# Re-ordering one attention and gating kernel: key parts, softmax, transposes, banks and small copies put in other places

## The chip, the cores and the metric

The kernel runs on the 8 cores of one Trainium2 chip; each core takes 2 of the 16 batches and none talks to another. The metric is the device time of the slowest core, in microseconds (us), as a median of repeated runs. A core has the engines TensorE (PE in the profile, PEld for its weight loads), VectorE (DVE), ScalarE (ACT), GpSimd (POOL) and SyncE (SP, which only issues transfers). Each works through its own list of instructions in order and waits on semaphores where it needs another's result.

## The reference

Two layers, each added to its input. The first is attention of 16 heads from the second sequence to the first, plus one weight for each position's own key; the second is a gated mixture of causal averages.

```python
q = (seq2 + b_self) @ Wq + bq;  k = concat(seq1 + b_prev, seq2 + b_self) @ Wk + bk
v = concat(seq1, seq2) @ Wv + bv
score = concat(where(mask, q @ k_prev.T * SCALE, -inf), (q * k_self).sum(-1) * SCALE)
w = softmax(score);  attn = w[:-1] @ v_prev + w[-1] * v_self
x1 = x + attn @ Wo + bo
ctx = causal_ema(x1);  wg = sigmoid(concat(x1, ctx) @ Wg.T + bg);  gated = x1 * wg
mod = 0.5 + sigmoid(gelu(x1 @ Wn1.T + bn1) @ Wn2.T + bn2)        # 16 modulators
temporal = sum_d causal_ema(gated * mod[d], tau[d]) * softmax(blend)[d]
gate = sigmoid(temporal @ Wtemp.T + btemp);  soma = gelu(x1 @ Wsoma.T + bsoma)
out = x1 + layernorm((soma * gate) @ Wout.T) * gamma + beta
```

Shapes: x and the second sequence are 16 x 256 x 256 in float32, 16 heads of 16 columns, 16 averages.

## The kernel before

Every engine's program is written out by hand, in five functions (`@block.tensor`, `scalar`, `vector`, `gpsimd`, `sync`). The order of the calls is the order in which an engine works. Semaphores order the engines among themselves; a list called `uses` names, for each of the eight PSUM banks (`m_bank`, `s_bank`, `o_bank` and `x_bank`, two of each), who writes it in turn and what must be done before the next one may.

Projections. q and k are needed with more than bf16's precision, so each is split into three bf16 parts: high (made by ScalarE, `high`), middle (`middle_q`, `middle_k` on VectorE at L974 and a copy on ScalarE, L748) and low. The parts go by transfers (`stack_parts`) into `q_stack` and `k_stack`, where a head's product of 97 rows gives a score of high precision.

The maxima loop (`for n in range(B * H + LAG)`, from L668 on TensorE). Step n has `max_scores` for head n (L473, 0 to 15 are batch 0, 16 to 31 batch 1): its product goes to one of the two `m_bank`s, and VectorE takes each row's maximum (`maximum`, L1011). 14 steps later `scores` (L493) makes the same scores transposed for head s = n - 14, with the row's maximum subtracted: three more rows of `q_stack` hold it. ScalarE makes their exponentials (`weights`, L793). The maxima reach `q_stack` in this way, for eight heads at a time: VectorE splits them (`top_parts`, L1020 to L1033), TensorE transposes them (`top_rows`, L482), ScalarE copies them out and issues a transfer (`top_copy`, L776 and L780). Score 0, 8, 16 and 24 each wait for such a transfer. Between the two kinds of product stand quarters of other products (keys and values of both batches, L389), the products of exponentials and values (`values`, L506), and in two steps three products on a constant tile (`keep_warm`, L418). VectorE's loop also holds `middle_k(1)`, `self_products(1)` and, ahead of it, `blend_softmax` (L1229 to L1234).

After the loop. `sums_natural` transposes the sums, VectorE divides (`normalised`, L1043 to L1052, with POOL's product `self_pv`, L1381), `attended` transposes (L413), ScalarE copies (`attention_t`, L803), `attention_out` multiplies by wo (L380), `first_residual` adds x and the bias `bias_o` (L1060). `bias_o` is bo + bv @ wo, which TensorE makes in `output_bias` in step 23. Then come, for each batch, `hidden`, `modulators`, `input_gate` (its tanh is `gate` on ScalarE, L840; `gated_of` is L1094), `gated_natural`, `near` 0 to 7 (L571; the products with gated are L1104 and L1112, POOL adds them up at L1400), `far` and `blended` (states, L1122), `soma_of`, `from_states` (L594), `x1_natural` and its sum with beta (`second_residual`, L1135), `output_gate`, `out_rows` (L616) and the norm (`centre`, L1150 to L1159, and `normed`, L1168). The work of batch 1 stands between that of batch 0.

## Time and profile before

| what | us |
|---|---|
| runs before | 116.43, 116.71, 119.3; median 116.71 |
| the profiled execution | 116.6 |
| its span on the slowest core (core 3) | 114.8 |
| spans of the eight cores | 113.8 to 114.8 |
| busy: PE, PEld, DVE, ACT, POOL | 99.7, 70.5, 81.6, 52.9, 46.0 |

The span runs from a core's first instruction to its last, and the time of the execution has 1.8 us around it. Busy shares are means over stages that have different limits, so they don't tell what a change in one stage is worth. The chain that ended last, followed back from the end, shows at each moment which engine or transfer the end was waiting for. A timeline lists an engine's instructions with start and length; where the engine stood idle before one, the row ends with how long and with whose work ended it.

### The profile page before, as it was taken

The numbers are of one execution on the slowest core, as the hardware profiler recorded it, in microseconds if no ns is written. First come the engines' busy times: TensorE is split into PE (matmuls) and PEld (weight loads), VectorE is DVE, ScalarE is ACT, GpSimd is POOL, SyncE is SP. The second block draws the span as 40 slices with busy tenths as digits, with TensorE's granted clock in tenths as the row PEclk, the third lists the DMA queues.
The fourth block names the chain that finished last, engine by engine and source line by source line (L and its number), as shares of the span: only waits on it lengthen the run. The fifth ranks groups of instructions, "written<-read, shape, count | busy, mean of one in ns | idle before, by whom it ended". The sixth has DMA issues, their size and how long they took to land.

```text
span 114.8 us, 1968 instructions; the slowest of 8 cores (113.8 to 114.8 us)
## 1 busy us (share of the span) xinstructions
PE 99.7 (87%) x687; PEld 70.5 (61%) x687; DVE 81.6 (71%) x189; ACT 52.9 (46%) x106; POOL 46.0 (40%) x66
## 2 busy tenths in 40 slices
PE   4958798979799697999999999979999999799820
PEld 2315776667488364444386566857778988699610
DVE  2476888799997964979279891638986277637981
ACT  4936659724236827677677545265121222020300
POOL 6568874277300300000098800035565918450220
PEclk9999999999999999999999999999999999999996
DMA  4798479969823800000000000000000000000022
GB/s 36 135 318 251 58 202 241 223 237 204 218 60 131 241 0 7 0 4 6 0 4 0 0 6 0 0 0 0 0 3 0 0 9 0 0 0 0 0 91 91
DMA packets 7190, 7.96 MB, mean 69 GB/s; under 512 B 1557, under 2 KB 5415, under 8 KB 7181
## 3 DMA queue, kind: packets, MB, share of 16 engines
q1 hardware_dynamic: 6721, 7.35, 25.8%
q0 software_dynamic: 352, 0.45, 1.8%
q8 instruction: 5, 0.08, 0.3%
q10 hardware_dynamic: 108, 0.05, 0.2%
q14 instruction: 4, 0.03, 0.1%
HBM read 4.04 MB, written 0.52 MB: 40 GB/s over the span
## 4 chain that ended last, share of the span: by engine, by line
PE 39%; DVE 25%; issue 11%; DMA 8%; ACT 6%; POOL 5%; POOLq 1%; SPq 1%; DVEq 0%
DVE row_max L1011 6%; PE o_bank L506 6%; PE x_bank L380 5%; DMA x2t<-in_x2t 5%; PE s_bank L493 4%; PE o_bank L380 4%; POOL qk_room L1400 4%; DMA q_stack<-top_t 4%; PE m_bank L551 3%; PE m_bank L473 2%; DVE x_bits L955 2%; PE x_bank L389 2%; DVE qf L1069 2%; ACT probs L793 2%; PE s_bank L380 2%
## 5 line engine op out<-in xcount | busy, mean ns | idle before, releaser
L1011 DVE TENSOR_REDUCE row_max<-m_bank 128x2 f32<-128x512 f32 x32 | 21.0, 688 | 4.5 <-PE m_bank L473 4.1
L793 ACT ACTIVATE probs<-s_bank 128x512 f32<-128x512 f32 x29 | 16.9, 599 | 6.9 <-PE s_bank L493 6.0
L473 PE MATMUL m_bank<-k_stack,q_stack 97*128 97x256 bf16 x64 | 12.4, 275 | 1.5 <-DVE row_max L1011 1.4
L493 PE MATMUL s_bank<-q_stack,k_stack 100*128 100x256 bf16 x58 | 10.8, 276 | 1.4 <-ACT probs L793 1.0
L506 PE MATMUL o_bank<-probs,v_ones 128*32 128x256 f32 x128 | 10.0, 390 | 0.0
L1391 POOL TENSOR_TENSOR state_in<-far_in,mod_n 128x512 f32<-128x512 f32 (+1 forms) x4 | 4.6, 1166 | 10.9 <-DVE mod_n L1083 10.9
L418 PE MATMUL o_bank<-warm 128*128 128x512 bf16 x17 | 6.7, 567 | 2.6 <-DVE warm L1177 1.4
L1400 POOL TENSOR_TENSOR qk_room<-qk_room 128x448 f32<-128x448 f32 (+2 forms) x6 | 5.6, 934 | 7.1 <-DVE qk_room L1112 6.9
L493 PEld LDWEIGHTS s_bank<-q_stack,k_stack 100*128 100x128 bf16 x58 | 4.1, 99 | 6.6 <-ACT probs L793 3.0
L1409 POOL TENSOR_SCALAR soma_room<-blend,pow_col 128x256 f32<-128x256 f32 x2 | 0.9, 477 | 17.9 <-DVE blend L1240 17.9
L473 PEld LDWEIGHTS m_bank<-k_stack,q_stack 97*128 97x128 bf16 x64 | 4.9, 99 | 4.7 <-DVE row_max L1011 3.3
L1400 POOL TENSOR_TENSOR qk_room<-qk_room,v_self 128x384 f32<-128x384 f32 (+3 forms) x8 | 6.0, 746 | 2.6 <-DVE v_self L1112 1.4
L418 PEld LDWEIGHTS o_bank<-warm 128*128 128x128 bf16 x17 | 2.2, 136 | 6.6 <-issue 3.3
L1381 POOL TENSOR_TENSOR self_pv<-v_self,self_p 128x512 f32<-128x512 f32 x2 | 2.1, 1055 | 8.2 <-issue 8.2
L506 PEld LDWEIGHTS o_bank<-probs,v_ones 128*32 128x32 f32 x128 | 2.6, 108 | 3.3 <-issue 2.7
L1404 POOL TENSOR_TENSOR rstd<-var_eps,minus_half 128x2 f32<-128x2 f32 x2 | 1.4, 711 | 7.8 <-DVE var_eps L1155 7.8
L389 PE MATMUL x_bank<-wv_rest,x_top 128*128 128x256 f32 x12 | 4.4, 365 | 0.0
L1094 DVE SCALAR_TENSOR_TENSOR kf<-qf,x1t 128x512 f32<-128x512 f32 x2 | 1.6, 825 | 3.5 <-ACT qf L840 3.5
L1069 DVE TENSOR_TENSOR_SCAN qf<-sp_u,x1t 128x256 f32<-128x256 f32 x4 | 3.9, 1026 | 0.0
L738 ACT ACTIVATE x_top<-x_bits 128x516 fp32r<-128x516 f32 x4 | 2.5, 634 | 2.8 <-DVE x_bits L955 2.8
L799 ACT ACTIVATE o_t<-o_bank 128x512 f32<-128x512 f32 x4 | 2.4, 596 | 3.0 <-PE o_bank L506 2.2
L389 PE MATMUL s_bank<-x_rest,wk_top 128*128 128x258 f32 (+1 forms) x8 | 2.4, 302 | 1.3 <-DVE x_rest L960 1.1
(290 smaller groups left out, 276.6 us busy)
## 6 DMA issues: line engine op xcount, KB each, us to landing
q_stack<-qk_room SPq DMA_DIRECT2D x12, 128.0 KB, 3.7
k_stack<-qk_room SPq DMA_DIRECT2D x9, 128.0 KB, 2.7
x2t<-in_x2t SPq DMA_DIRECT2D x2, 258.0 KB, 6.2
xt<-in_xt SPq DMA_DIRECT2D x2, 258.0 KB, 6.8
wg<-in_wg SPq DMA_DIRECT2D x1, 512.0 KB
out<-result SPq DMA_DIRECT2D x4, 128.0 KB, 1.8
k_stack<-qk_room POOLq DMA_DIRECT2D x3, 128.0 KB, 4.0
soma_room<-in_wq SPq DMA_DIRECT2D x1, 256.0 KB, 5.0
```

The source lines that it names most:

```text
L380: ins = mm(dst, lhs(k), rhs(k), start=(k == (kbs[0] if first is None else first)), stop=(k == (kbs[-1] if last_of is None else last_of)))
L389: last = mm(dst, x(k), y(k), start=(k == 0 and i == 0), stop=(k == NB - 1 and i == 2))
L418: mm(dst[:, :], warm[:, 0:P], warm[:, :], start=True, stop=True)
L473: last = mm(dst[:, T * t:T * t + T], q_stack[b][rows, slot(h), blk(t)], k_stack[b][rows, slot(h), :], start=True, stop=True)
L493: last = mm(dst[:, T * k:T * k + T], k_stack[b][rows, slot(h), blk(k)], q_stack[b][rows, slot(h), :], start=True, stop=True)
L506: last = mm(dst[32 * j:32 * j + 32, T * (g % 2):T * (g % 2) + T], v_ones[b][:, k, h, :], probs[:, h % 8, k, :], start=(k == 0), stop=(k == ...
L551: last = mm(dst[:, T * e:T * e + T], wg[:, k, blk(e)], x1t[b][:, k, :] if k < NB else ctx_t[:, k - NB, :], start=(k == 0), stop=(k == 2 * ...
L793: fn(probs[:, h % 8, :, :], halves(bank_of[f"a{h}", b]), ACT.Exp, scale=SCALE).then_inc(probs_ready.sem, 1)
L1011: v.reduce_max(row_max[b][:, :, h], halves(bank_of[f"m{h}", b]), AX.X).then_inc(max_ready.sem, 1)
L1069: last = v.tensor_tensor_scan(ctx_t[:, c, :], sp_u[:, 0:1].to_broadcast([P, T]), x1t[b][:, c, :], 0.0, ALU.mult, ALU.add)
L1391: last = g.tensor_tensor(state_in[:, lo:hi, :], far_in[:, lo:hi, :], mod_n[:, k, :].unsqueeze(1).to_broadcast([P, hi - lo, D]), ALU.mult)
L1400: g.tensor_tensor(rows, rows, near_p[n % len(near_p)][:, :, 0:CH - n], ALU.add).then_inc(near_added.sem, 1)
```

## The change

- VectorE: `blend_softmax` moves from ahead of the maxima to behind maximum 20; `middle_k(1)` from behind maximum 1 to ahead of maximum 0; ScalarE makes the high parts of k for batch 1 right behind those of q.
- TensorE: `top_rows(0, 0)` stands behind the product of maximum 10 (it stood ahead of it), `top_rows(0, 1)` ahead of the product of maximum 19 (it stood behind that step's other products); the two groups of three `keep_warm` in the loop go.
- ScalarE: `self_weights(0)`, on which POOL's `self_pv` waits, moves from behind exponential 2 to behind the tops' copy at exponential 5.
- bv: ScalarE adds it in `attention_t`, which becomes two halves; `output_bias`, `bias_o` and VectorE's addition go; `attention_out` takes the halves as they come, and `first_residual` adds bo.
- Banks: `far` and `near` 2 and 3 change places in the list of banks' uses, as do `x1n` and the first gate of batch 1.
- `gated_natural(0)` stands ahead of `attention_out(1)`; ScalarE's gate tanh of batch 0 ahead of `modulators(0)`, and VectorE's `gated_of(0)` too; `x1_natural(1)` behind `output_gate(1)`, and `second_residual(1)` behind `mixed_of(1)`.

```diff
-            later += [(f"near{n}", near_prod, n + 1) for n in range(2)]
+            later += [(f"near{n}", near_prod, n + 1) for n in range(4)]
             later += [("far0", states_ready, 1), ("far1", states_ready, 2)]
-            later += [(f"near{n}", near_prod, n + 1) for n in range(2, CH)]
+            later += [(f"near{n}", near_prod, n + 1) for n in range(4, CH)]
             later += soma_use if b else []
-            later += [("yt", temporal_ready, 1), ("x1n", x1_beta_ready, 1)]
-            later += [("gate0", gate_t_ready, 1)] if b else [("gate", gate_t_ready, NB)]
+            later += [("yt", temporal_ready, 1)]
+            later += [("gate0", gate_t_ready, 1), ("x1n", x1_beta_ready, 1)] if b else [
+                ("x1n", x1_beta_ready, 1), ("gate", gate_t_ready, NB)]
...
             def attention_out(b):
-                wait(pe, attn_t_ready, b, 1)
-                projected("wo", pe_wo, b, wo, attn_t)
+                pe.wait_ge(loaded_rest, LOADED_REST)
+                dst = bank("wo", b)
+                for e in range(NB):
+                    for k in range(NB):
+                        if e == 0:
+                            wait(pe, attn_t_ready, b, k + 1)
+                        last = mm(dst[:, T * e:T * e + T], wo[:, k, blk(e)], attn_t[:, k, :], start=(k == 0),
+                                  stop=(k == NB - 1))
+                last.then_inc(pe_wo.sem, 1)
...
-            after_score = {5: [lambda: top_rows(0, 1)], 12: [lambda: top_rows(1, 0)],
+            after_score = {12: [lambda: top_rows(1, 0)],
                            20: [lambda: top_rows(1, 1)], 21: [blend_rows], 22: [lambda: sums_natural(0)],
-                           23: [output_bias], 25: [lambda: attended(0)], 27: [lambda: attention_out(0)],
+                           25: [lambda: attended(0)], 27: [lambda: attention_out(0)],
                            29: [lambda: hidden(0)]}
...
                     scores(s // H, s % H)
+                    if s == 5:
+                        top_rows(0, 1)
                 if n < B * H:
                     max_scores(n // H, n % H)
+                    if n == 10:
+                        top_rows(0, 0)
...
-                    if n in (3, 7):
-                        wait(pe, q_ready, 1, 1)
-                        for _ in range(3):
-                            keep_warm(s_bank[0])
-                    if n == 9:
-                        top_rows(0, 0)
...
             attended(1)
+            gated_natural(0)
             attention_out(1)
-            gated_natural(0)
...
-            x1_natural(1)
             out_rows(0)
             output_gate(1)
+            x1_natural(1)
             out_rows(1)
...
                 wait(act, pe_at, b, 1)
-                fn(attn_t[:, :, :], halves(bank_of["at", b]), ACT.Copy).then_inc(attn_t_ready.sem, 1)
+                for e in range(NB):
+                    fn(attn_t[:, e, :], halves(bank_of["at", b])[:, e, :], ACT.Identity, bias=col("bv", e))\
+                        .then_inc(attn_t_ready.sem, 1)
...
             high(q_part, "q", pe_q, q_high, bias_q, 1)
+            high(k_part, "k", pe_k, k_high, bias_kp, 1)
             self_scores(0)
             part_copy(q_part[1][1], q_res, q_res_made, q_mid, 1)
             whole_q(1)
-            high(k_part, "k", pe_k, k_high, bias_kp, 1)
...
-                if h == 2:
-                    self_weights(0)
                 if h == 5:
                     top_copy(0, 1)
+                    self_weights(0)
...
             hidden(0)
+            gate(gate_g, "wg", pe_wg, gate_g_ready, 0, 0)
             modulators(0)
             attention_t(1)
-            gate(gate_g, "wg", pe_wg, gate_g_ready, 0, 0)
...
             middle_q(1)
-            blend_softmax()
+            middle_k(1)
             for n in range(B * H):
                 maximum(n // H, n % H)
-                if n == 1:
-                    middle_k(1)
+                if n == 20:
+                    blend_softmax()
...
             normalised(1)
+            gated_of(0)
             modulators(0)
-            gated_of(0)
...
             mixed_of(0)
-            second_residual(1)
             averages(1)
             centre(0)
             mixed_of(1)
+            second_residual(1)
             normed(0)
```

How that moves the instructions. First VectorE, at the start of the maxima loop; `self_pv` and `attn` are here the rooms of the middle parts of q and k of batch 1, `row_max` is a head's maximum.

```order
 L974 SCALAR_TENSOR_TENSOR self_pv<-s_bank,bias_q,qk_room 128x256 x2
-L1229 TENSOR_REDUCE blend_s<-blend_t 128x2
-L1230 RECIPROCAL blend_s<-blend_s 128x2
-L1231 TENSOR_SCALAR blend_s<-blend_s 128x2
-L1232 TENSOR_TENSOR blend_t<-blend_t,blend_s 128x32
-L1234 COPY blend<-blend_t 128x256
-L1011 TENSOR_REDUCE row_max<-m_bank 128x2 x2
 L974 SCALAR_TENSOR_TENSOR attn<-s_bank,bias_kp,qk_room 128x256 x2
-L1011 TENSOR_REDUCE row_max<-m_bank 128x2 x4
+L1011 TENSOR_REDUCE row_max<-m_bank 128x2 x6
 L1005 SCALAR_TENSOR_TENSOR self_prod<-o_bank,bias_ks,qf 128x256 x2
 L1011 TENSOR_REDUCE row_max<-m_bank 128x2 x2
```

The five steps of the softmax are gone from here (they stand behind maximum 20), and the k parts follow the q parts directly, with six maxima behind them instead of two ahead and four behind.

Then TensorE in step 19 of the loop, before: score 5, maximum 19, a quarter of values, products of exponentials and values, and at the end the second tops' transposes (`top_part`).

```order
L493 MATMUL s_bank<-q_stack,k_stack 128x256 x2
L473 MATMUL m_bank<-k_stack,q_stack 128x256 x2
L389 MATMUL x_bank<-wv_rest,x_top 128x256
L389 MATMUL x_bank<-wv_top,x_rest 128x256
L389 MATMUL x_bank<-wv_top,x_top 128x256
L506 MATMUL o_bank<-probs,v_ones 32x256 x4
L482 MATMUL x_bank<-ident_b,top_part 24x128 x2
```

The same step in the change:

```order
L494 MATMUL s_bank<-q_stack,k_stack 128x256 x2
L483 MATMUL x_bank<-ident_b,top_part 24x128 x2
L474 MATMUL m_bank<-k_stack,q_stack 128x256 x2
L390 MATMUL x_bank<-wv_rest,x_top 128x256
L390 MATMUL x_bank<-wv_top,x_rest 128x256
L390 MATMUL x_bank<-wv_top,x_top 128x256
L507 MATMUL o_bank<-probs,v_ones 32x256 x4
```

The transposes went ahead of the product of maximum 19, on which VectorE's next maximum waits; the lines are one higher since a line was added above.

Last VectorE near the end, from the mixture of batch 0 to the second norm: `xt` is here the room of x1 + beta of batch 1, `x2t` that of the centred rows.

```order
 L1143 SCALAR_TENSOR_TENSOR mixed<-gate_room,soma_room 128x256 x2
-L1135 TENSOR_TENSOR xt<-s_bank,gamma_beta 128x2x256
 L1130 TENSOR_TENSOR temporal<-qk_room,s_bank 128x512
 L1150 BN_STATS stats<-x_bank 128x6
...
 L1159 SCALAR_TENSOR_TENSOR x2t<-m_bank,mean_var,gamma_beta 128x256
 L1143 SCALAR_TENSOR_TENSOR mixed<-x_bits 128x256 x2
+L1135 TENSOR_TENSOR xt<-o_bank,gamma_beta 128x2x256
 L1168 SCALAR_TENSOR_TENSOR result<-x2t,rstd 128x256 x2
 L1150 BN_STATS stats<-o_bank 128x6
```

The sum with beta moved from ahead of the last averages to between batch 1's mixture and batch 0's result.

## Rows read from the trace of the kernel before

**Rows 1.** Chain that ended last, 20 to 32 us: start, length, engine, tile, line.

```profile
20.74 0.88 DVE self_pv L974 x2
...
22.38 1.31 DVE blend L1234
...
25.00 0.78 DVE attn L974 x2
25.78 2.39 DVE row_max L1011 x4
...
28.86 1.29 DVE row_max L1011 x2
...
31.38 0.09 DVE top_part L1031
```

**Rows 2.** TensorE's timeline, 22 to 46 us: start, length, line, tiles, idle before.

```profile
22.45 0.38 PE L473 MATMUL m_bank<-k_stack,q_stack 97*128 97x256 bf16 x2
...
31.72 0.28 PE L482 MATMUL x_bank<-ident_b,top_part 128*24 128x128 bf16 x2 [0.77 <-DVE top_part L1033]
...
35.09 0.40 PE L493 MATMUL s_bank<-q_stack,k_stack 100*128 100x256 bf16 x2
...
40.20 0.39 PE L473 MATMUL m_bank<-k_stack,q_stack 97*128 97x256 bf16 x2 [0.69 <-DVE row_max L1011]
...
44.28 0.39 PE L493 MATMUL s_bank<-q_stack,k_stack 100*128 100x256 bf16 x2 [0.30 <-DMA q_stack<-top_t]
...
45.37 0.39 PE L493 MATMUL s_bank<-q_stack,k_stack 100*128 100x256 bf16 x2 [0.47 <-ACT probs L793]
```

**Rows 3.** TensorE's timeline, 58 to 100 us.

```profile
58.49 0.95 PE L380 MATMUL x_bank<-cols,wo 128*128 128x1 f32 x8
...
76.89 1.99 PE L380 MATMUL o_bank<-qk_room,wo 128*128 128x256 f32 x8 [0.69 <-ACT qk_room L803]
...
99.02 0.64 PE L571 MATMUL s_bank<-mod_stack,near_w 96*128 96x128 f32 x4 [0.61 <-DVE qk_room L1122]
```

**Rows 4.** ScalarE's timeline, 14 to 77 us.

```profile
14.17 0.47 ACT L756 ACTIVATE qk_room<-s_bank,bias_kp 128x256 bf16<-128x256 f32 x1
...
19.82 0.82 ACT L756 ACTIVATE qk_room<-s_bank,bias_q 128x256 bf16<-128x256 f32 x2
...
32.45 1.18 ACTq L780 DMA_DIRECT2D q_stack<-top_t  x1
...
76.23 0.60 ACT L803 ACTIVATE qk_room<-o_bank 128x512 f32<-128x512 f32 x1 [0.29 <-PE o_bank L413]
```

**Rows 5.** The chain that ended last, 38 to 104 us.

```profile
38.48 0.87 DVE top_part L1031
...
42.05 2.19 DMA q_stack<-top_t
...
59.47 1.01 DVE attn L1052
...
103.42 0.46 PE s_bank L413 x4
```

**Rows 6.** Stretches: length, five engines' busy time, PE's clock, DMA share, GB/s.

```profile
31.00:31.50 0.50, 0.00 (x0) 0.00 (x0) 0.47 (x3) 0.00 (x0) 0.00 (x0) 1.00 0.81 223
...
32.00:32.50 0.50, 0.50 (x6) 0.47 (x5) 0.41 (x2) 0.37 (x1) 0.00 (x0) 1.00 0.45 139
```

**Rows 7.** DMA issues: tiles, queue, count, KB each, us from issue to landing.

```profile
k_stack<-mask_rows POOLq DMA_DIRECT2D x2, 8.0 KB, 3.9
```

**Rows 8.** POOL's timeline, 34 to 46 us.

```profile
38.25 1.06 POOL L1381 TENSOR_TENSOR self_pv<-v_self,self_p 128x512 f32<-128x512 f32 x1 [8.24 <-issue]
```

**Rows 9.** VectorE's timeline, 103 to 110 us.

```profile
103.90 0.69 DVE L1135 TENSOR_TENSOR xt<-s_bank,gamma_beta 128x512 f32<-128x512 f32 x1 [2.53 <-PE s_bank L413]
...
108.20 0.88 DVE L1168 SCALAR_TENSOR_TENSOR result<-x2t,rstd 128x256 f32<-128x256 f32 x2
...
109.37 0.43 DVE L1150 BATCH_NORM_STATS2 stats<-o_bank 128x6 f32<-128x256 f32 x1 [0.29 <-PE o_bank L616]
```

More of the change, by code:

```diff
@@ L43 @@
 NPARTS = 3
-DVE_TAUS, DVE_LOG, DVE_SOFT, DVE_EXP, DVE_BLEND, DVE_NEAR, DVE_DONE = 2, 3, 8, 10, 15, 16, 18
+DVE_TAUS, DVE_LOG, DVE_SOFT, DVE_EXP, DVE_BLEND, DVE_NEAR, DVE_DONE = 2, 3, 8, 10, 15, 16, 17
 ACT_EXP = 7
@@ L85, in pair @@
             return [sem(f"{name}{b}") for b in range(B)]
-        counts = {"pe_max": H, "pe_top": 2, "pe_score": H, "pe_av": 4, "pe_on": 2, "pe_near": CH, "pe_far": 2, "pe_out": 2, "top_t_ready": 2, "probs_ready": H, "o_ready": 2, "max_ready": H, "top_chain": 12, "num_chain": 5, "mod_chain": 3, "near_prod": CH, "states_ready": 2, "norm_chain": 7, "pe_gate": NB, "gate_t_ready": NB, "mixed_ready": NB, "result_ready": NB, "near_added": CH - 1, "pe_q": NB, "pe_k": NB,
+        counts = {"pe_max": H, "pe_top": 2, "pe_score": H, "pe_av": 4, "pe_on": 2, "pe_near": CH, "pe_far": 2, "pe_out": 2, "top_t_ready": 2, "probs_ready": H, "o_ready": 2, "max_ready": H, "top_chain": 12, "num_chain": 5, "mod_chain": 3, "near_prod": CH, "states_ready": 2, "norm_chain": 7, "pe_gate": NB, "gate_t_ready": NB, "mixed_ready": NB, "result_ready": NB, "near_added": CH - 1, "attn_t_ready": NB, "pe_q": NB, "pe_k": NB,
                   "q_high": NB, "k_high": NB, "q_res_made": NB, "k_res_made": NB}
@@ L112, in build @@
         head_of = sb("head_of", [P, H // NB])
-        bias_q, bias_kp, bias_ks, bias_o = (sb(n, [P, NB]) for n in ("bias_q", "bias_kp", "bias_ks", "bias_o"))
+        bias_q, bias_kp, bias_ks = (sb(n, [P, NB]) for n in ("bias_q", "bias_kp", "bias_ks"))
         half_b = sb("half_b", [P, 5])
@@ L254, in build @@
                  ("top1", 1, x_bank[0], (top_t_ready, 1, 2)),
-                 ("blend", 0, x_bank[1], (set_up, 0, DVE_NEAR)), ("bias_o", 0, x_bank[0], (set_up, 0, DVE_DONE))]
+                 ("blend", 0, x_bank[1], (set_up, 0, DVE_NEAR))]
         for b, four in ((0, m_bank + x_bank[::-1]), (1, s_bank + o_bank)):
-            later = [("on0", num_chain, 2), ("on1", num_chain, 4), ("at", attn_t_ready, 1), ("wo", x1_ready, 1),
+            later = [("on0", num_chain, 2), ("on1", num_chain, 4), ("at", attn_t_ready, NB), ("wo", x1_ready, 1),
                      ("h1", hid_ready, 1)]
@@ L627, in blend_rows @@
                 last.then_inc(set_pe, 1)
-            def output_bias():
-                pe.wait_ge(loaded_rest, LOADED_REST)
-                dst = bank("bias_o", 0)
-                for e in range(NB):
-                    last = product(dst[:, e:e + 1], lambda k: wo[:, k, blk(e)], lambda k: col("bv", k), range(NB))
-                last.then_inc(set_pe, 1)
             pe.wait_ge(set_dve, 1)
@@ L1060, in first_residual @@
                     last = v.scalar_tensor_tensor(x1t[b][:, c, :], halves(bank_of["wo", b])[:, c, :],
-                                                  bias_o[:, c:c + 1], xt[b][:, c, :], ALU.add, ALU.add)
+                                                  col("bo", c), xt[b][:, c, :], ALU.add, ALU.add)
                 last.then_inc(x1_ready.sem, 1)
@@ L1271, in _ @@
             normalised(0)
-            dve.wait_ge(set_pe, 2)
             dve.wait_ge(loaded_rest, LOADED_REST)
-            step(v.tensor_tensor(bias_o[:, :], bank_of["bias_o", 0][:, 0:NB], cols[:, COLS["bo"]:COLS["bo"] + 2],
-                                 ALU.add))
             step(v.tensor_scalar(wout[:, :, :], wout[:, :, :], 0.5, None, ALU.mult))
```

## The prediction

> **What bounds the kernel now.** I read the spans of the cores first (113.8 to 114.8 us, at a mean clock of 0.99 or more, so one core tells for all), then the chain that ended last, then the timeline of each engine around the places that the diff touches. The profiled execution took 116.6 us: a span of 114.8 and 1.8 around it. No single engine sets the end. Up to 20.7 us loading and splitting do; from there to about 32 us VectorE does, with the 32 maxima; from about 32 us on TensorE's instruction order does, with short waits in it. So each edit is priced at the place where it stands. "Maximum n" and "score n" are the steps of head n, counted over both batches (0 to 31).
>
> The reader should see three things. VectorE's queue between 20.7 and 30.2 us has next to no idle time, and holds two pieces that are no maxima: the blend softmax, whose copy alone takes 1.31 us, and the k parts, 0.78 us [rows 1]. TensorE meanwhile waits for it, or fills its slots with products on a constant tile. Later, at maximum 19 and scores 8 and 9, TensorE stands still for a maximum, for a transfer of the tops and for an exponential in turn [rows 2], and towards the end it stands still for VectorE [rows 3].
>
> **Step 1, the start of the maxima loop: 1.7 us.** VectorE is free at 21.62 (20.74 + 0.88). Before, the softmax fills it until 23.7, two maxima follow, and the k parts come at 25.00 [rows 1]. In the change the k parts come at once: ScalarE forms their high half right behind the q half (which starts at 19.82; a pair takes 0.82, so 21.4 for the k pair) [rows 4]. VectorE is then free at 22.4, but maximum 0 has its product only at 22.45 + 0.38 [rows 2], so it starts at 22.9. Six maxima at 0.60 (2.39 for four) give 26.5; the self product (25.78 + 2.39 = 28.17 to 28.86, 0.69) gives 27.2; two more maxima (1.29) give 28.45, against 28.86 + 1.29 = 30.15 now [rows 1]. The saving is 1.7. TensorE has 0.60 of work a head here, which is as much as VectorE, so the two run level; if each handover costs 0.05, 0.3 is lost. The fillers cost nothing and save nothing once VectorE sets the pace.
>
> **Step 2, to score 0: 1.8 us, less 0.3.** The first tops' transposes start 1.57 after that end now (31.72) [rows 2], so at 30.0; maximum 10's product goes ahead of them and no longer delays VectorE. Score 0 comes 3.37 after the transposes now (35.09) [rows 2]; with that product out of the stretch I take 3.2, so 33.25, 1.84 sooner. But score 0 also needs the tops in q_stack. ScalarE issues that transfer 0.73 after the transposes begin (32.45) [rows 4], so at 30.75. The same transfer in a quiet stretch takes 2.19 [rows 5], so it lands at 32.95 and waits for nothing. The new place is not quiet: batch 1's stacks still use 0.81 of the DMA engines at 31 us and end near 32.5 [rows 6]. The nearest small transfer beside such traffic (8 KB, the mask rows) took 3.9 [rows 7]; by that row the tops land at 34.65 and score 0 is 1.4 late. The delay lies between 0 and 1.4; I take 0.3, near the quiet end, since the traffic ends before the transfer's second half, and the old place began as the traffic ended and had no wait. SyncE's loads of the last weights wait for the same transfer and start as much sooner; nothing needs them before soma.
> The Trainium skill ("DMA: Bandwidth & Descriptors", section "Queues, rings and completion order") has each DMA engine take turns between the queues that have work, packet by packet, so that a small transfer of ScalarE's queue is not held behind all of SyncE's. By that rule the delay would be about 0 and the whole sum 0.3 better; by the row of 3.9 it would be 1.1 worse.
>
> **Step 3, score 0 to score 9: 1.2 us more.** Maximum 19's product starts 5.11 after score 0 (40.20) and waits for VectorE [rows 2], where a cast of 16 columns took 0.87 instead of the 0.09 of its twin [rows 1, 5], because POOL's self_pv product ran from 38.25 for 1.06 [rows 8]. Score 0's exponentials come first now and self_p after the second tops, so POOL runs later and the cast is short again: 0.78 less. TensorE's own order, with the second transposes ahead of maximum 19, then sets 4.4: the gain is 2.55. From there to score 8 it is 4.08 now, of which 0.45 from start to start is the wait for the tops' transfer (44.28; the row shows 0.30 of it as idle) and 0.2 the transposes [rows 2]; both go, the transfer being issued 0.2 after exponential 5 and landing 0.4 ahead: 3.2. Score 9 (45.37) waits for exponential 8 as now [rows 2], and the value copy that ScalarE makes before it takes 0.2 back: **3.0** at score 9, less the 0.3.
> The moved softmax stands behind maximum 20, where TensorE's order sets the pace, not VectorE. It takes 0.8 and its copy, which may be as long as now, POOL's self_pv being close by: 0.8 to 2.1 [rows 1]. Queued behind it are maxima 21 and 22. TensorE needs 21 only for product 23, two heads on, and a head takes over 1 us here (44.28 to 45.37) [rows 2]: the cost is 0, at most 0.5. The readers of the softmax and of self_pv come behind score 21 only.
>
> **Step 4, bv in the copy: 0.** The eight small products of bv with wo (0.8 to the next start, from 58.49) go [rows 3], with one VectorE add. Behind them stands `attended(0)`, which needs attn, ready at 59.47 + 1.01 = 60.48 [rows 5], and starts right then: TensorE reaches it sooner and waits, and score 24 between them waits for the last tops anyway. Cover gone, it would give up to 0.8. The copy becomes two half copies with a bias: a pair of that size takes 0.82, one alone 0.47, the whole copy 0.60 [rows 4]. In batch 0 two steps of TensorE stand between the copy and the product, so nothing is late.
>
> **Step 5, around 76 us: 0.15 us.** attention_out(1) starts at 76.89 after 0.69 of waiting for the copy [rows 3]. Now the gated transposes (0.46, as such four take) [rows 5] fill the wait, as the gate's tanh is made before the modulators' and VectorE forms gated first; and the product starts with the first half, 0.13 sooner. Behind it stands hidden(1), which waits for VectorE's x1 after that product, so only the 0.15 passes, not the 0.46. The range is 0 to 0.46. The new banks let near 2 and 3 go without waiting for products 0 and 1; there TensorE waits for nothing now: 0.
>
> **Step 6, the end: 0.6 us.** For batch 1, near 4 and 5 no longer need states 0 and 1. TensorE waits at 99.02 with four small steps to go, 0.2 each [rows 3]; three of them now go before, and soma follows 0.4 sooner. The x1 transposes (103.42, 0.46) [rows 5] move behind the gate products, so out_rows(0) and with it VectorE's first norm come 0.86 sooner. But the add of beta (0.69), which stood in a wait at 103.90, now stands on VectorE between mixed(1) and the first result (108.20, 0.88) [rows 9]. Mixed(1) ends at 107.4, so the second norm's first instruction comes at 108.8 instead of 109.37 [rows 9]: 0.6. Without that add it would be 0.86; if TensorE were late, 0.3.
>
> **The sum.** 3.0 - 0.3 + 0.15 + 0.6 = 3.45, from 116.6 to 113.15. The median of the runs shown is 0.1 higher than the profiled one: **113.2 us**, 3% less.
>
> **Rivals.** (a) The tops' first transfer is held by the stacks: 1.4 instead of 0.3 at score 0. The traffic speaks for it [rows 6, 7], the quick landing at the old place against it. Gain 2.35: 114.3. (b) In the loop VectorE and TensorE, now level, lose at each handover: 0.05 for each of the 32 maxima is 1.6, the gain 1.9, the time 114.8. Against it: the chain's maxima ran at 0.60 with both engines full [rows 1]. (c) The end on the other side: without fillers TensorE idles more between 27 and 32 us (about 0.65 at heads 8 and 10) and its granted clock falls from 2.4 to 1.2 GHz. From 3.5 us of full-speed work done at the low level on, the gain is gone; if the 8 us from 27 to 35 ran so, some 6 us of work would double, and the time would be 119. Against it: the stretch with TensorE idle for the whole of 31.0 to 31.5 us stood at clock 1.00 [rows 6].
> The Trainium skill ("TensorE: Matmul & The Clock Gate", section "Part 1: The HAM clock gate") lets the clock follow how busy the array has lately been, which is the rule behind (c); the row above shows no fall after such a pause.
> (d) The products of bv count after all, and the beta add hides: 0.8 more: 112.4.
>
> **How the numbers follow.** Forecast 0.58, (a) 0.18, (b) 0.12, (c) 0.05, (d) 0.07. The time is the forecast's. The range takes in the forecast, (a), (d) and the edge of (b): 112.3 to 114.8. 2%, about what a measurement can tell, is 2.33 us: below 114.4 is faster. Half of (a) counts as faster: 0.58 + 0.09 + 0.07 = 0.74; the other half and (b) are the same: 0.21; (c) is slower: 0.05.
>
> **What would show it.** Maximum 7 ends 1.7 sooner and no softmax stands before it; the k parts follow the q parts at once; score 0 starts at 33.2 to 33.6, or waits for the tops' transfer to 34.6; the cast behind maximum 16 takes about 0.1; score 9 is 2.7 sooner; `attended(0)` is preceded by a wait of some 0.8 for attn; attention_out(1) starts 0.15 sooner relative to its transposes; the stretch from batch 1's near 4 to the second norm is 0.6 shorter. Wrong it would be if the granted clock fell below 1.00 between 27 and 40 us, if score 0 waited, or if maximum 16 waited for batch 1's stacks, which land near 32.5 against a need at 35.1.

## The result and the profile after

The changed kernel is faster: the ratio of its time to that of the kernel before is 0.968 (95% interval 0.965 to 0.971), and in a second comparison (below) 0.970 (0.968 to 0.972). Its profiled execution took 112.64 us (span 110.8 and 1.8 around it) against 116.6; the forecast was 113.2. The median of its four runs, 113.97, contains two in which cores of one die ran at a lower clock, which the ratio leaves out.

The top of the page for the changed kernel (busy times, the clock row, the chain):

```profile
span 110.8 us, 1939 instructions; the slowest of 8 cores (110.4 to 110.8 us)
PE 97.9 (88%) x673; PEld 69.3 (63%) x673; DVE 77.9 (70%) x188; ACT 52.7 (48%) x108; POOL 45.6 (41%) x66
...
PEclk9999999999999999999999999999999999999997
...
PE 51%; DVE 20%; issue 10%; POOL 6%; DMA 5%; ACT 3%; POOLq 1%; SPq 1%; DVEq 0%; ACTq 0%
```

TensorE is busy for 1.8 us less than before and VectorE for 3.7. Of VectorE's part 2.9 lies in three instructions that took longer before, each beside a product of POOL's: the softmax's copy (1.30, here 0.29), the cast behind maximum 16 (0.94, here 0.17) and the first cut of an input (1.58, here 0.43). So "busy" holds waiting too, here VectorE's waiting for POOL.

That cut has nothing to do with the change, and its part must come off first. The q parts on VectorE start at 20.74 before [rows 1] and at 20.14 here, though nothing that was changed stands ahead of them. In the kernel before, VectorE and POOL show:

```profile
6.83 1.58 DVE L955 TENSOR_SCALAR x_bits<-x2t 128x516 int32<-128x516 int32 x1 [0.17 <-DMA x2t<-in_x2t]
```

```profile
6.83 1.30 POOL L1340 TENSOR_TENSOR wq_rest<-soma_room,o_t 128x512 fp32r<-128x512 f32 x1 [2.00 <-DVE o_t L955]
```

In the changed kernel VectorE shows:

```profile
7.42 0.43 DVE L955 TENSOR_SCALAR x_bits<-x2t 128x516 int32<-128x516 int32 x1 [1.73 <-DMA x2t<-in_x2t]
```

The input x2t landed sooner before, but wq landed later (VectorE's first cut of it starts at 6.24 there and at 5.26 here), so POOL's product with wq began together with the cut of x2t, which ended 0.28 behind it. In the kernel before the cut overlaps that product on six of the eight cores; there it takes 0.52 to 1.58 and ends 0.28 or 0.29 behind the product, and on the other two it takes 0.43. On the profiled core it ends at 8.41, against 7.85 in the changed kernel: 0.56 of the 0.60. So 0.60 is added to the times after, and of the 4.0 between the spans (114.8 and 110.8) the change made 3.4.

VectorE's timeline in the changed kernel, loop and end:

```profile
20.14 0.88 DVE L974 SCALAR_TENSOR_TENSOR self_pv<-s_bank,bias_q,qk_room 128x256 f32<-128x256 f32 x2 [0.76 <-ACT qk_room L755]
20.94 0.86 DVE L974 SCALAR_TENSOR_TENSOR attn<-s_bank,bias_kp,qk_room 128x256 f32<-128x256 f32 x2
22.08 3.68 DVE L1011 TENSOR_REDUCE row_max<-m_bank 128x2 f32<-128x512 f32 x6 [0.28 <-PE m_bank L474]
25.68 0.87 DVE L1005 SCALAR_TENSOR_TENSOR self_prod<-o_bank,bias_ks,qf 128x256 f32<-128x256 f32 x2
26.46 1.28 DVE L1011 TENSOR_REDUCE row_max<-m_bank 128x2 f32<-128x512 f32 x2
...
35.89 0.17 DVE L1031 CAST top_part<-top_res 128x16 bf16<-128x16 f32 x1
...
40.51 0.29 DVE L1234 COPY blend<-blend_t 128x256 f32<-128x256 f32 x1
...
104.05 0.69 DVE L1135 TENSOR_TENSOR xt<-o_bank,gamma_beta 128x512 f32<-128x512 f32 x1
104.65 0.88 DVE L1168 SCALAR_TENSOR_TENSOR result<-x2t,rstd 128x256 f32<-128x256 f32 x2
105.44 0.43 DVE L1150 BATCH_NORM_STATS2 stats<-o_bank 128x6 f32<-128x256 f32 x1
```

They answer to [rows 1] and [rows 9]. The k parts follow the q parts, no softmax stands before maximum 0, and six maxima run at 0.60 without a gap. Maximum 7 ends at 27.74, or 28.34 with the offset, against 30.15. The cast behind maximum 16 takes 0.17 as a row. The softmax's copy takes 0.29 at its new place, against 1.30 at the old one. There, at 22.38 [rows 1], POOL had just begun a product:

```profile
22.36 1.16 POOL L1363 TENSOR_TENSOR qk_room<-self_pv,qk_room 128x512 bf16<-128x512 f32 x1 [2.49 <-ACT qk_room L748]
```

This is so on all eight cores of the kernel before, and again on all eight of e2, which has the softmax at its old place. By these rows 1.0 of the softmax's 2.1 was a wait for POOL.

TensorE's timeline in the changed kernel:

```profile
21.66 0.38 PE L474 MATMUL m_bank<-k_stack,q_stack 97*128 97x256 bf16 x2
...
27.20 0.39 PE L474 MATMUL m_bank<-k_stack,q_stack 97*128 97x256 bf16 x2 [0.63 <-DVE row_max L1011]
...
29.35 0.28 PE L483 MATMUL x_bank<-ident_b,top_part 128*24 128x128 bf16 x2
...
32.59 0.39 PE L494 MATMUL s_bank<-q_stack,k_stack 100*128 100x256 bf16 x2
...
37.16 0.39 PE L474 MATMUL m_bank<-k_stack,q_stack 97*128 97x256 bf16 x2
...
40.69 0.39 PE L494 MATMUL s_bank<-q_stack,k_stack 100*128 100x256 bf16 x2
...
42.02 0.39 PE L494 MATMUL s_bank<-q_stack,k_stack 100*128 100x256 bf16 x2 [0.72 <-ACT probs L792]
...
55.99 0.39 PE L494 MATMUL s_bank<-q_stack,k_stack 100*128 100x256 bf16 x2 [0.30 <-ACT probs L792]
...
57.17 0.66 PE L414 MATMUL x_bank<-ident,attn 128*128 128x128 f32 x4 [0.22 <-DVE attn L1052]
...
72.22 0.63 PE L414 MATMUL o_bank<-ident,attn 128*128 128x128 f32 x4
...
73.51 1.96 PE L531 MATMUL o_bank<-qk_room,wo 128*128 128x256 f32 x8 [0.22 <-ACT qk_room L803]
...
95.61 0.42 PE L579 MATMUL o_bank<-mod_stack,near_w 96*128 96x64 f32 x2 [0.19 <-DVE qk_room L1122]
```

Against [rows 2, 3]: the waits ahead of maximum 19's product and, for the tops' transfer, ahead of score 8 are gone; the wait for an exponential at score 9 has grown from 0.47 to 0.72. Towards the end 0.69 became 0.22 and 0.61 became 0.19.

| point | gain forecast | gain shown (offset taken off) |
|---|---|---|
| end of maximum 7 | 1.7 | 1.8 |
| score 0 (32.59) | 1.84, less 0.3 | 1.9 |
| maximum 19's product (37.16) | 2.55, less 0.3 | 2.44 |
| score 8 (40.69) | 3.2, less 0.3 | 2.99 |
| score 9 (42.02) | 2.7 | 2.75 |
| attention_out(1) (73.51) | 2.85 | 2.78 |
| second norm's first instruction (105.44) | 3.45 | 3.33 |
| span | 3.45 | 3.4 |

### The profile page after: what moved, and what is told of

The parts are those of the page before. It is cut to its first block, busy times and chain, and to the rows that moved or that the text cites. A ratio compares the mean times of both kernels' runs of the same rounds, so it can differ in the third digit from the quotient of the medians.

```text
span 110.8 us, 1939 instructions; the slowest of 8 cores (110.4 to 110.8 us)
## 1 busy us (share of the span) xinstructions
PE 97.9 (88%) x673; PEld 69.3 (63%) x673; DVE 77.9 (70%) x188; ACT 52.7 (48%) x108; POOL 45.6 (41%) x66
## 4 chain that ended last, share of the span: by engine, by line
PE 51%; DVE 20%; issue 10%; POOL 6%; DMA 5%; ACT 3%; POOLq 1%; SPq 1%; DVEq 0%; ACTq 0%
PE o_bank L507 8%; DVE row_max L1011 6%; PE s_bank L494 6%; DMA x2t<-in_x2t 5%; PE m_bank L474 5%; POOL qk_room L1397 4%; PE x_bank L381 3%; PE m_bank L559 3%; PE o_bank L381 3%; PE x_bank L390 3%; PE s_bank L390 2%; DVE qf L1069 2%; PE o_bank L531 2%; PE x_bank L458 2%; PE s_bank L602 2%
## 5 line engine op out<-in xcount | busy, mean ns | idle before, releaser
L1388 POOL TENSOR_TENSOR state_in<-far_in,mod_n 128x512 f32<-128x512 f32 (+1 forms) x4 | 4.1, 1054 | 10.9 <-DVE mod_n L1083 10.9
L390 PE MATMUL x_bank<-wv_top,x_rest 128*128 128x256 f32 x12 | 3.4, 281 | 0.0
```

The costliest lines, as they stand in the source:

```text
L390: last = mm(dst, x(k), y(k), start=(k == 0 and i == 0), stop=(k == NB - 1 and i == 2))
L1388: last = g.tensor_tensor(state_in[:, lo:hi, :], far_in[:, lo:hi, :], mod_n[:, k, :].unsqueeze(1).to_broadcast([P, hi - lo, D]), ALU.mult)
```

## The experiments

Ratios are to the kernel before, run on the same chip; e5 is the changed kernel itself and the mark for the others (1% is 1.16 us). e5 to e8 ran on one chip and the others on another. Where a run's interval meets e5's (e7, e8, e10, e11), the trace carries the reading. Times in traces are aligned at the start of maximum 0 (22.08 in the changed kernel), where the text doesn't say otherwise.

**e1: the kernel before with step 1 alone.**

```diff
-            blend_softmax()
+            middle_k(1)
...
-                if n == 1:
-                    middle_k(1)
+                if n == 20:
+                    blend_softmax()
...
+            high(k_part, "k", pe_k, k_high, bias_kp, 1)
             self_scores(0)
...
-            high(k_part, "k", pe_k, k_high, bias_kp, 1)
```

> The kernel before with step 1 alone: k parts ahead of maximum 0, softmax behind maximum 20, the high parts of k right behind those of q; the two groups of fillers stay. By the prediction (fillers cost nothing) maximum 7 ends 1.7 us sooner and nothing behind it gives that back: the time is 1.7 us shorter, ratio 0.985. The rival, that fillers count once TensorE and VectorE run level (a group of three takes 0.8 of TensorE, a head 0.60 on either engine): the group ahead of product 4 makes maximum 4 late by 0.6 to 0.8, so maximum 7 ends only 0.9 to 1.1 sooner, ratio 0.991. In both the cast behind maximum 16 stays at 0.9, since POOL's self_pv product moves with it, and score 8 still waits for the tops' transfer.

0.995 (0.994 to 0.997), 0.55 us, a third of step 1's 1.7. The trace shows two reasons. VectorE on core 5 (maximum 4), and TensorE on core 2, the slowest (maximum 0's product):

```profile
25.39 1.29 DVE L1011 TENSOR_REDUCE row_max<-m_bank 128x2 f32<-128x512 f32 x2 [0.54 <-PE m_bank L473]
```

```profile
22.38 0.38 PE L473 MATMUL m_bank<-k_stack,q_stack 97*128 97x256 bf16 x2 [0.79 <-DMA q_stack<-qk_room]
```

On core 5 maximum 4 waits 0.54 for TensorE, which is busy with the fillers; aligned at the first self product (18.80 here, 19.10 before), maximum 7 ends and score 9 starts 1.19 sooner. That is close to the rival's 0.9 to 1.1. On cores 2, 3, 4 and 6 maximum 0's product waits besides, 0.24 to 0.79 (on core 2 the row names batch 0's stacks, on the others it names nothing), and the slowest core makes the time.

**e2: the changed kernel without step 1.**

```diff
-            middle_k(1)
+            blend_softmax()
...
-                if n == 20:
-                    blend_softmax()
+                if n == 1:
+                    middle_k(1)
...
-            high(k_part, "k", pe_k, k_high, bias_kp, 1)
             self_scores(0)
...
+            high(k_part, "k", pe_k, k_high, bias_kp, 1)
```

> The changed kernel with step 1 alone undone (softmax ahead of the maxima, k parts behind maximum 1, as before). If the steps add up, it loses 1.7 us against the changed kernel and keeps 1.8 of the gain against the one before: ratio 0.985 to before. If steps 1 and 3 share one wait (a late start hides the earlier second transposes and the short cast), it loses less than 1.2 and keeps more than 2.2: ratio below 0.981. If step 3 lives on step 1, it keeps less than 1.2: ratio above 0.990.

0.987 (0.985 to 0.989): 1.95 of the 3.5 lost. In the trace, aligned at the q parts, maximum 7 ends 1.80 later, score 9 starts 1.82 later, and the span is 1.87 longer. Step 1 is worth 1.8 to the end, and the other steps add to it rather than share it.

**e3: the changed kernel with the fillers back.**

```diff
+                    if n in (3, 7):
+                        wait(pe, q_ready, 1, 1)
+                        for _ in range(3):
+                            keep_warm(s_bank[0])
```

> The changed kernel with the two groups of three fillers put back behind products 3 and 7. By the prediction they cost and save nothing: ratio to the changed kernel 1.000, and the granted clock is 1.0 in both. By rival (c), the clock, the fillers save time wherever the clock had fallen: shorter. If they count because TensorE and VectorE are level, the first group (0.8 of TensorE) makes maximum 7 end 0.6 to 0.8 later, the second hides in the wait of 0.63 ahead of product 8, and the time is 0.5 to 0.8 longer: ratio 1.005 to 1.007 to the changed kernel.

0.978 (0.975 to 0.981), 0.9 more than e5. The trace puts 0.63 of it at the end of maximum 7, by the first group alone (VectorE's timeline, maximum 4; there is no such wait in the changed kernel), and 0.65 at score 9:

```profile
25.14 1.29 DVE L1015 TENSOR_REDUCE row_max<-m_bank 128x2 f32<-128x512 f32 x2 [0.54 <-PE m_bank L474]
```

So their removal is a part of step 1. Before, VectorE was behind and hid them; with VectorE ahead they are on the path. From 22 to 40 us the granted clock is 1.00 with and without them.

**e4: the changed kernel with `output_bias` back.**

```diff
-                           25: [lambda: attended(0)], 27: [lambda: attention_out(0)],
+                           23: [output_bias], 25: [lambda: attended(0)], 27: [lambda: attention_out(0)],
...
-                    fn(attn_t[:, e, :], halves(bank_of["at", b])[:, e, :], ACT.Identity, bias=col("bv", e))\
+                    fn(attn_t[:, e, :], halves(bank_of["at", b])[:, e, :], ACT.Copy)\
...
-                                                  col("bo", c), xt[b][:, c, :], ALU.add, ALU.add)
+                                                  bias_o[:, c:c + 1], xt[b][:, c, :], ALU.add, ALU.add)
```

> The changed kernel with output_bias put back (eight small products of bv with wo behind score 23, VectorE's add to bias_o); the copy of attn stays in two halves, without a bias. By the prediction they cost nothing, as attended(0) waits for attn: ratio to the changed kernel 1.000. By rival (d) all of their 0.8 counts: ratio 1.007. By the waits of the changed kernel's trace (0.30 ahead of score 25 and 0.22 ahead of attended(0)) 0.5 of the 0.8 is covered and 0.3 counts at attended(0), which VectorE's add of 0.2 to 0.3 behind attn doesn't change: ratio 1.003.

0.976 (0.973 to 0.978), 0.7 more than e5, but not for the eight products. TensorE's timeline:

```profile
22.23 0.38 PE L474 MATMUL m_bank<-k_stack,q_stack 97*128 97x256 bf16 x2 [0.47 <-issue]
...
57.72 0.66 PE L414 MATMUL x_bank<-ident,attn 128*128 128x128 f32 x4
...
72.77 0.63 PE L414 MATMUL o_bank<-ident,attn 128*128 128x128 f32 x4
...
73.96 1.97 PE L531 MATMUL o_bank<-qk_room,wo 128*128 128x256 f32 x8
```

Maximum 0 is 0.57 later already: its product waited on four cores (0.26 to 0.59), as in e1, for the stacks as it seems, though these rows name nothing. Behind that the eight products cost nothing: attended(0) is 0.55 later (57.72 against 57.17), no more than maximum 0. And attention_out(1), without a wait, comes 1.19 behind attended(1), against 1.29 in the changed kernel. ScalarE's timelines, e4 first, show why:

```profile
73.44 0.66 ACT L810 ACTIVATE qk_room<-o_bank 128x256 f32<-128x256 f32 x2 [0.29 <-PE o_bank L414]
```

```profile
72.89 0.84 ACT L803 ACTIVATE qk_room<-o_bank,cols 128x256 f32<-128x256 f32 x2 [0.29 <-PE o_bank L414]
```

The two half copies take 0.66 without the bias and 0.84 with it. Aligned at maximum 0, and so without its late start, e4's last result comes 0.11 sooner than the changed kernel's.

**e5: the changed kernel again, unaltered.**

> The changed kernel itself, unaltered, so that it stands beside the other runs of this group. e4 left open why its maximum 0 started 0.6 us later on some cores, its product having waited for batch 0's stacks: if the landing of the stacks differs from execution to execution, the changed kernel shows such cores too (product 0 preceded by a wait of 0.2 to 0.8), and its ratio is above 0.968, at 0.970 to 0.975; if it was the code of e4, product 0 is again without a wait on all cores and the ratio is 0.968.

0.970 (0.968 to 0.972). Product 0 waits on none of the eight cores, nor on any core of e2, e3 and e6 to e12. In the kernel before, it waits on two cores (0.67 and 0.32), and there VectorE is still at the softmax, so nothing is late. By these waits it is the code of e4 that makes its maximum 0 late, and not the one execution, though the ratio is not the 0.968 of that case. The other runs point the same way: such waits stand in the three kernels that have `output_bias` (before, e1 and e4), on 10 of 24 cores, and on none of the 88 cores of the other eleven runs. In those three, the k parts that SyncE issues between 9 and 24 us took 3.9 to 5.1 us to land (median of a core), elsewhere 3.3 to 4.2. The rows of the profiled cores of e4 and of the changed kernel:

```profile
k_stack<-qk_room SPq DMA_DIRECT2D x3, 128.0 KB, 4.5
```

```profile
k_stack<-qk_room SPq DMA_DIRECT2D x3, 128.0 KB, 3.7
```

The work of `output_bias` itself comes over 30 us after the wait. The edit also adds a room, `bias_o`, declared ahead of both stacks; whether that slows the transfers is not shown, and the mechanism stays open.

**e6: self_weights(0) back behind exponential 2.**

```diff
+                if h == 2:
+                    self_weights(0)
                 if h == 5:
                     top_copy(0, 1)
-                    self_weights(0)
```

> The changed kernel with self_weights(0) back behind exponential 2, so that POOL's self_pv product runs earlier. By step 3 it lies beside the cast behind maximum 16, which takes 0.9 again instead of 0.1, and the second transposes, now ahead of product 19, come 0.7 to 0.8 later: product 19, score 8 and score 9 as well, ratio 1.006 to 1.007 to the changed kernel. The rival, that later waits hide it (score 9 waits 0.72 for an exponential anyway): the cast is long, product 19 late, but score 9 less than 0.3 late, ratio below 1.003.

0.975 (0.973 to 0.976), 0.56 more than e5; score 9 is 0.54 later. Of VectorE's and POOL's timelines, the cast and POOL's product:

```profile
35.86 0.94 DVE L1032 CAST top_part<-top_res 128x16 bf16<-128x16 f32 x1
```

```profile
35.72 1.06 POOL L1379 TENSOR_TENSOR self_pv<-v_self,self_p 128x512 f32<-128x512 f32 x1 [7.85 <-issue]
```

The cast, 16 columns, ends at 36.80, as POOL's product does (36.78). With it out of the way the same cast takes 0.17. It was the overlap.

**e7: both `top_rows` back at their places.**

```diff
+            after_score = {5: [lambda: top_rows(0, 1)], 12: [lambda: top_rows(1, 0)],
...
-                    if s == 5:
-                        top_rows(0, 1)
...
-                    if n == 10:
-                        top_rows(0, 0)
...
+                    if n == 9:
+                        top_rows(0, 0)
```

> The changed kernel with both top_rows back at their places (0,0 ahead of product 10, 0,1 behind step 19's other products). By steps 2 and 3: product 10 stands behind transposes that wait for VectorE and starts 0.5 later, which VectorE gives on as 0.2 to 0.3 at score 0; the second tops' transfer is issued 1 us later, of which 0.4 to 0.6 shows as a wait at score 8. Together 0.6 to 0.9 longer, ratio 1.005 to 1.008 to the changed kernel. The rival, that only the cast mattered and the places of the transposes don't: below 0.3 longer, no wait at score 8.

0.972 (0.970 to 0.974), 0.2 more than e5, with intervals that overlap. Score 0 is 0.1 later and score 8 0.33, with the transfer's wait of 0.23, but score 9 only 0.08: its exponential hides the rest. Score 10 is 0.19 later and the last result 0.18, since the moved softmax now meets POOL's self_pv. VectorE and POOL:

```profile
39.86 1.07 DVE L1229 TENSOR_SCALAR blend_s<-blend_s 128x2 f32<-128x2 f32 x1
```

```profile
39.85 1.06 POOL L1376 TENSOR_TENSOR self_pv<-v_self,self_p 128x512 f32<-128x512 f32 x1 [12.10 <-issue]
```

A step of two columns takes 1.07 instead of 0.17, and maximum 21 and product 23 come later for it. The rival had the size (below 0.3), but it expected no wait at score 8.

**e9: e6 and e7 together.**

> The changed kernel with self_weights(0) and both top_rows back at their places (e6 and e7 together). If the short cast and the earlier transposes share the stretch up to score 9, where an exponential behind the value copy is waited for, the two together cost more than one after the other: step 3 gives 1.2 from score 0 to score 9 and step 2 0.1, of which e6 and e7 showed 0.54 and 0.1 alone, so score 9 comes 0.9 to 1.3 later: ratio 1.008 to 1.012 to the changed kernel. If they only add up, 0.64: ratio 1.006.

0.980 (0.977 to 0.982), 1.1 more than e5; score 9 is 0.91 later, where e6 and e7 add up to 0.62, and the last result 0.92, where they add up to 0.74. TensorE at maximum 19's product and at scores 8 and 9:

```profile
37.77 0.39 PE L474 MATMUL m_bank<-k_stack,q_stack 97*128 97x256 bf16 x2 [0.69 <-DVE row_max L1010]
...
41.83 0.39 PE L494 MATMUL s_bank<-q_stack,k_stack 100*128 100x256 bf16 x2 [0.27 <-DMA q_stack<-top_t]
...
42.91 0.39 PE L494 MATMUL s_bank<-q_stack,k_stack 100*128 100x256 bf16 x2 [0.47 <-ACT probs L790]
```

The same product in e6:

```profile
37.67 0.39 PE L474 MATMUL m_bank<-k_stack,q_stack 97*128 97x256 bf16 x2 [0.32 <-DVE row_max L1012]
```

In both, the long cast makes the maximum late on which this product waits. In e6 the second transposes stand ahead of the product and fill a part of that wait; in e9 they stand behind it and fill nothing, so score 6 comes 0.19 later than in e6, and score 8 then waits 0.27 for the tops' transfer, which it doesn't in e6.

**e8: the x1 transposes and the beta add back.**

```diff
...
+            x1_natural(1)
             out_rows(0)
             output_gate(1)
-            x1_natural(1)
...
+            second_residual(1)
             averages(1)
             centre(0)
             mixed_of(1)
-            second_residual(1)
```

> The changed kernel with x1_natural(1) back ahead of out_rows(0), its banks and second_residual(1) ahead of averages(1). By step 6: out_rows(0) comes 0.46 later, but the beta add leaves VectorE's path between mixed(1) and the first result, so the second norm's first instruction comes 0.2 later: ratio 1.002 to the changed kernel. If the beta add costs nothing on VectorE (TensorE's out_rows(1) being what the second norm waits for), all 0.46 comes back: ratio 1.004. If the add costs all of its 0.69, the old order is the better one: 0.2 shorter, ratio 0.998.

0.973 (0.971 to 0.975), 0.37 more than e5; by the trace out_rows(0) is 0.43 later and the last result 0.26. The beta add takes back some 0.2, as forecast.

**e10: the banks of near 2 and 3, and step 5, undone.** The two are read at different places.

```diff
-            later += [(f"near{n}", near_prod, n + 1) for n in range(4)]
+            later += [(f"near{n}", near_prod, n + 1) for n in range(2)]
...
             attended(1)
+            attention_out(1)
             gated_natural(0)
-            attention_out(1)
...
```

> The changed kernel with two edits undone that are read at different places of the trace: the banks of near 2 and 3 and of the far products (first part of step 6), and step 5 (gated_natural(0) behind attention_out(1), ScalarE's gate tanh and VectorE's gated_of(0) behind the modulators). By the prediction hidden(1) comes 0.15 later, and soma(1) another 0.4, all of which passes to the end: 0.55, ratio 1.005 to the changed kernel. By the changed kernel's trace step 5 is worth only 0.05 at hidden(1): 0.4 to 0.45, ratio 1.004. If the wait at the near products is given back before out_rows(0): 0.05 to 0.15, ratio 1.001.

0.974 (0.971 to 0.976), 0.4 more than e5. TensorE's timeline:

```profile
73.40 1.97 PE L531 MATMUL o_bank<-qk_room,wo 128*128 128x256 f32 x8 [0.66 <-ACT qk_room L803]
...
95.49 0.64 PE L579 MATMUL s_bank<-mod_stack,near_w 96*128 96x128 f32 x4 [0.61 <-DVE qk_room L1122]
```

With the offset of 0.11 attention_out(1) and hidden(1) start where they do in the changed kernel: the transposes only filled a wait. The banks cost 0.36 at soma(1), and 0.34 at the last result.

**e11: other banks for scores 9 to 16**, a version meant to be better.

```diff
-THREE = range(9, 18)
+THREE = range(9, 17)
...
-        three = s_bank + [x_bank[1]]
+        three = [s_bank[1], x_bank[1], s_bank[0]]
```

> The changed kernel with other banks for scores 9 to 16, so that score 9 goes to the bank of score 7 instead of that of score 8 and doesn't wait for exponential 8, which stands behind ScalarE's value copy. If that exponential is what holds TensorE there, the wait of 0.72 ahead of score 9 falls below 0.1 and 0.5 to 0.7 of it reaches the end: ratio 0.994 to 0.996 to the changed kernel, 0.964 to 0.966 to the one before. If the wait only moves to score 10 or 11 (ScalarE being late itself), the time stays: 1.000 to the changed kernel.

0.966 (0.963 to 0.969), 0.5 less than e5. In TensorE's timeline score 9 comes 0.85 sooner and waits for nothing; score 10 is still 0.62 sooner, and the last result 0.52:

```profile
41.18 0.38 PE L494 MATMUL s_bank<-q_stack,k_stack 100*128 100x256 bf16 x2
```

**e12: e11 with ScalarE's copy of v_self behind exponential 2.**

```diff
-                if h == 1:
+                if h == 2:
                     self_values(1)
```

> e11 with ScalarE's copy of v_self for batch 1 behind exponential 2 instead of behind exponential 1. Score 4 waits 0.28 for exponential 2, which stands behind that copy: the wait goes, 0.2 to 0.3 more than e11, ratio 0.997 to 0.998 to e11. If score 5 then waits for exponential 3 as long, or product 18 for the copy: nothing, 1.000 to e11.

0.966 (0.964 to 0.967), as e11. Score 4 comes 0.27 sooner, and at once TensorE waits 0.34 for a maximum at the next product:

```profile
36.04 0.39 PE L474 MATMUL m_bank<-k_stack,q_stack 97*128 97x256 bf16 x2 [0.34 <-DVE row_max L1011]
```

## What held in the prediction and what missed, step by step

**The sum.** The gain held, 3.4 between the aligned spans for 3.45 forecast; in part this is luck, as misses below cancel. The time of the profiled execution came out 0.56 below the forecast, and the offset of 0.60 covers that: it lies ahead of the change, in the long first cut on the core from whose time the sum was taken. Undone apart and read at the last result, step 1 is worth 1.81 (e2), steps 2 and 3 together 0.92 (e9), the banks 0.34 (e10), the x1 transposes 0.26 (e8) and bv -0.11 (e4): 3.22, and 3.36 with the 0.14 of the first half (step 5), against 3.44 there.

**Step 1** gave 1.8 for 1.7. The 0.3 that handovers might have cost did not come. Of the copy's 1.31 that it counts there, 1.0 goes with POOL's product beside it. One sentence of it misled: that the fillers "cost nothing and save nothing once VectorE sets the pace". They cost nothing as long as VectorE is behind; put back they cost 0.65 (e3), and with them step 1 gives 1.2 (e1). The term was right because the change takes them away.

**Step 2.** The delay of the tops' transfer was 0, not 0.3. ScalarE's and SyncE's issue rows:

```profile
30.07 1.19 ACTq L779 DMA_DIRECT2D q_stack<-top_t  x1
```

```profile
32.37 0.33 SPq L331 DMA_DIRECT2D wsoma<-in_wsoma  x1
```

SyncE's load waits for that transfer and is issued 2.3 behind it, so it landed in about the 2.19 of a quiet stretch [rows 5], though the stacks still used 0.72, then 0.38 of the DMA engines (next to last column of the stretches of the changed kernel):

```profile
30.00:30.50 0.50, 0.50 (x7) 0.47 (x5) 0.50 (x2) 0.04 (x1) 0.00 (x0) 1.00 0.72 213
30.50:31.00 0.50, 0.50 (x7) 0.45 (x6) 0.50 (x1) 0.00 (x0) 0.00 (x0) 1.00 0.38 121
```

Score 0 waited for nothing, and rival (a) falls. The Trainium skill ("DMA: Bandwidth & Descriptors", section "Queues, rings and completion order") has the DMA engines take turns between queues packet by packet; the transfer at 30.07 agrees with it, and the 3.9 of [rows 7] was no measure for it.

**Step 3.** The cast came as forecast. Score 9 did too (2.75 for 2.7), but by two misses that cancel: the delay of 0.3 did not come, and this step gave 0.85 where it said 1.2. Maximum 19's product and score 8 came 0.1 and 0.2 less early than the steps said without the delay, and the exponential behind the value copy took back 0.24 for 0.2, in a wait of 0.72. e11 shows that this wait was to be had with other banks. The softmax behind maximum 20 took 0.8 + 0.3 of VectorE (39.67 to 40.80), and neither score 8 nor score 9 names VectorE as what it waited for.

**Step 4**, bv, was priced at 0 with a wait of 0.8 ahead of attended(0) as the proof. The waits there are 0.30 and 0.22, but the eight products cost nothing (e4), so rival (d) falls as a mechanism. Two things the step missed. With `output_bias` back, the changed kernel is 0.7 slower, its maximum 0 being 0.57 late (e4, e5): near the 0.8 of (d), but by another way. And the copy: it compared 0.82 for a pair and 0.60 for the whole in batch 0 alone, and in batch 1 nothing stands between the copy and attention_out(1). The bias adds 0.18 to the pair and 0.1 to the path. The Trainium skill ("ScalarE: Activation LUTs", section "What ACT_TABLE_LOAD costs") puts each per-partition operand at some 93 ns an instruction; the two copies' 0.18 agrees.

**Step 5** was mis-sized: 0.15 forecast, 0.04 shown (from attended(1), at 75.56 before, to attention_out(1) it was 1.33 and is 1.29). The start with the first half is worth the 0.14 that e4 shows (1.33 to 1.19), but the bias of step 4 takes 0.1 of it; the gated transposes save nothing (e10).

**Step 6** gave 0.6 for 0.6: 0.34 for the banks (0.4 forecast at soma) and 0.26 for the transposes, the add of 0.69 taking back the rest.

**Rivals (b) and (c)** fall. Six maxima took 3.68, so 0.60 from one to the next, with TensorE level. TensorE's clock (the number behind the five engines) in two stretches of the changed kernel, the first with 0.7 us of its standing still:

```profile
27.00:32.00 5.00, 4.32 (x35) 3.61 (x36) 4.64 (x13) 1.17 (x3) 0.71 (x3) 1.00 0.66 178
32.00:40.00 8.00, 7.63 (x70) 5.25 (x70) 6.30 (x16) 5.11 (x11) 0.92 (x1) 1.00 0.52 135
```

It stands at the upper level, 2.4 GHz, without the fillers. The Trainium skill ("TensorE: Matmul & The Clock Gate", section "Part 1: The HAM clock gate") has the clock follow how busy the array has lately been; a fall of it is shown nowhere in this stretch.

## What to carry to other kernels

Work that is hidden is hidden by something: when an edit removes the cover, price again what it covered (the fillers, 0.65 us, and the landing of batch 0's stacks, up to 0.8, cost nothing until VectorE was early). Two edits at one wait were worth more together (0.92 us) than apart (0.56 and 0.18), so undo them singly and together before calling one of them useless. After each removed wait look for the next one in the same queue: other banks for eight scores gave 0.5 us that the change had left. Before taking a long VectorE instruction for work, see what POOL does beside it.

## What was not expected

- A bias from a column made each of ScalarE's half copies 0.09 us longer (two took 0.84 with it and 0.66 without), which took back 0.1 of the 0.14 that the start with the first half saved.
- Kernels that differ in a small product near 58 us (`output_bias`) differ in the landing of transfers issued before 24 us: medians of 3.9 to 5.1 us with it and of 3.3 to 4.2 without. Why is open.
- A cast of 16 columns took 0.94 when it began 0.14 after POOL's product of two inputs in SBUF, and both ended within 0.02. The softmax's copy (1.30 for 0.29), a step of it in e7 (1.07 for 0.17) and the first cut of x2t (up to 1.58 for 0.43) show the same. In the changed kernel two other steps of the softmax (the first TENSOR_REDUCE and RECIPROCAL, 39.67 to 40.05) ran beside self_pv (39.09 to 40.15) at their usual 0.17 to 0.18. The Trainium skill ("SBUF — State Buffer", section "Who interferes with whom") lets a cast, where it runs in a two-port mode, and a GpSimd operation exclude each other for a whole instruction; e6's rows agree.
